# Decoder layer on eight cores: two tiles prepared ahead of the attention loop instead of four, and a ring of two score pairs

## The chip, the cores and the metric

One Trainium2 chip runs the program on all 8 of its cores. Each core has a tensor engine (PE, with its weight loads as PEld), a vector engine (DVE), a scalar engine (ACT), GpSimd (POOL) and a sync engine (SP) that issues DMAs. Every core works on its own eighth of the batch and none talks to another. The metric is the device time of the slowest core in microseconds; a profiled execution also gives the span of each core, from its first to its last instruction.

## The reference

A post-norm decoder layer over 64 sequences of 64 tokens with 256 channels:

```
x = LN(x + attn(x));  x = LN(x + xattn(x, ctx));  x = LN(x + ffn(x))
attn:   qk = where(allowed, -1e9, ...); out = softmax(qk) v; return out Wo + bo
xattn:  q, k, v = W{q,k,v} applied over the 64 positions + bias; rotary on q and k
        scores = q k^T / sqrt(8) over 256 x 256 channels, 8 heads; softmax; Wo + bo
ffn:    h = gelu(silu(bitlinear(x, w1, b1))); LN(h, ln_g, ln_b); bitlinear(h, w2, b2)
```

With 64 positions every place of the first attention is masked alike, so that it is a mean of the values of each sequence. `bitlinear` normalises a row, quantises it to 8 bits and multiplies with ternary weights.

## The kernel before

A core holds 8 sequences as 4 tiles of 128 rows (two sequences each) by 256 channels. Each engine has its own list of instructions, written out by hand; semaphores order the lists against each other. The program has three stages.

**Preparation.** Per tile: the means of x over each sequence (`means`, L633), these through the value weights (`mean_values`, L646), the result spread and multiplied with Wo (`attend_mean`, L657), plus x and its bias (`first_sum`, L1012), the first norm (tokens, L1020), the q projection (`project_q`, L680) and rotation on DVE (`rotate_q`). From ctx come k (`project_k`, L666) and v (`project_v`, L673). q and k are each split into two halves of 16 bits, by DVE for tile 0 and by POOL (`split_k`, `split_q`) for the others, and SP copies the halves with four DMAs for q and four for k into stacks of 32 rows (`q_stack`, `k_stack`, L292) that the score matmuls read. `sum_bounds` and `judge` decide per tile, or for tiles 2 and 3 together, whether the exponents stay small (`wild`). Tile 0 has its own small loads; tiles 1 to 3 share the "rest" loads, and their means and values are made together.

**The attention loop.** A tile has 4 sets of 4 heads. Per set `score_set` (L707) writes two pairs of score banks of 2 KB a partition each, ACT takes the exponential of a pair (`exp`, L498, 128x1024, 32 in all), and `weigh` (L724) multiplies with the values. PE does `score_set(s)`, then some early filling work, then `weigh(s-1)`, then some late filling work (`fill`). With three pairs of score banks `exp(n)` releases the bank of pair n+3. Per tile ACT copies two weighed halves (`keep_o`, L504), PE turns them (`turn_o`, L737, and `turn_back`, L744), ACT copies again (`keep_rows`, L509), PE projects (`project_out`, L749) and DVE makes the second sum (`second_sum`, L1140).

**The tail.** The feed-forward part of the four tiles: `turn_tokens` (L771), `up` (L787, L789), silu, gelu, norm, quantisation, `turn_hidden`, `down`, the third norm and four stores.

SP issues its DMAs strictly in its list's order: the loads, then the stacks of tiles 0, 1 and 2, nine rows of b1 (`b_rows`, L307), three loads of constants, and only then the stacks of tile 3. A DMA that waits for a semaphore holds up all behind it.

Of the kernel before, what the change touches and what calls it, by code (L numbers as in the profile page):

```python
# [42 lines left out]
SCORE_PAIRS = 3  # L43
# [7 lines left out]
JUDGED = ((0,), (1,), tuple(range(2, TILES)))  # L51
# [4 lines left out]
QK_COLS = PICK + PAIRS  # L56


def build(nc, x, ctx_in, attn_w, qk_w, rope, vo_w, bo_attn, w1t, w2t, b1, ln_g, ln_b, b2, out):
    with ExitStack() as stack:  # L60
# [24 lines left out]
        eye16 = sb("eye16", [P, P], F16)  # L85
        bo_attn_s = sb("bo_attn_s", [P, DIM])
# [39 lines left out]
        bound_top = [sb(f"bound_top{g}", [len(tiles), 1]) for g, tiles in enumerate(JUDGED)]  # L126
        wild = [sb(f"wild{g}", [len(tiles), 1], I32) for g, tiles in enumerate(JUDGED)]
# [34 lines left out]

        score = [stack.enter_context(nc.psum_tensor(f"score{i}", [P, 2, 512], F32)) for i in range(SCORE_PAIRS)]
        pv = stack.enter_context(nc.psum_tensor("pv", [P, 2, DIM], F32))
        misc = stack.enter_context(nc.psum_tensor("misc", [P, 512], F32))
        pv_flat = pv[:, :, :].rearrange("p a n -> p (a n)")
# [18 lines left out]
        bo_kept, x_biased = sem("bo_kept"), sem("x_biased")  # L185
# [40 lines left out]
        def if_wild(eng, register, t, general, calm):  # L226

            group = min(t, len(JUDGED) - 1)
            row = t - JUDGED[group][0]
            eng.wait_ge(wild_made, group + 1)  # L230
            eng.reg_load(register, wild[group][row:row + 1, 0:1])
# [5 lines left out]
        REST = TILES - 1  # L237
        GROUPS = ((0,), tuple(range(1, TILES)))

        def k_bank(t):  # L240
            return (score[0][:, 0, :], score[1][:, 0, :], score[2][:, 0, :], pv_flat)[t]

        def v_bank(t):
            return (score[0], score[1], score[2], score[0])[t][:, 1, 0:DIM]

        def attn_bank(t):
            return (misc, score[1][:, 0, :], score[2][:, 0, :], score[2][:, 1, :])[t][:, 0:DIM]
# [14 lines left out]
        def x_bank(t):  # L262
            return (misc[:, :], score[0][:, 0, :], score[1][:, 0, :], misc[:, :])[t]
# [5 lines left out]
        def _(sp):  # L269
            rest = slice(1, TILES)  # L270
            sp.dma_start(x_s[:, 0, :], x[:, 0, :]).then_inc(x_loaded[0], 16)
# [3 lines left out]

            load_attn_w(0)
            sp.dma_start(ctx_s[:, 0, :], ctx_in[:, 0, :]).then_inc(ctx_loaded[0], 16)
            sp.dma_start(qk_w_s[:, :], qk_w).then_inc(qk_w_loaded, 16)
            load_attn_w(1)
            sp.dma_start(bo_attn_s[:, :], bo_attn.partition_broadcast(P)).then_inc(bo_attn_loaded, 16)  # L280
            sp.dma_start(rope_s[:, :, :], rope).then_inc(rope_loaded, 16)
            sp.dma_start(vo_w_s[:, :], vo_w).then_inc(vo_w_loaded, 16)
            sp.dma_start(ctx_s[:, rest, :], ctx_in[:, rest, :]).then_inc(ctx_loaded[1], 16)
            sp.dma_start(x_s[:, rest, :], x[:, rest, :]).then_inc(x_loaded[1], 16)
# [9 lines left out]
            for t in range(TILES):  # L294
                stack_part(k_parts, 0, k_high, t, K_PART, k_stack[t], k_stacked)
                stack_part(k_parts, 1, k_low, t, K_PART, k_stack[t], k_stacked)
                if t == 1:
# [21 lines left out]
        def _(pool):  # L319
# [4 lines left out]
            def add_bo(t):  # L324
                if t < 2:
                    pool.wait_ge(x_loaded[t], 16)
                if t == 0:
                    pool.wait_ge(bo_attn_loaded, 16)
                pool.wait_ge(means_made, min(t, 1) + 1)
# [86 lines left out]
            zero_v(0)  # L416
            zero_v(1)
            add_bo(0)
            zero_v(2)
            zero_v(3)  # L420
            pool.wait_ge(v_zeroed, TILES)
            for t in range(TILES):
                for k in range(2):
                    last = nc.gpsimd.memset(v_of_set(t, k)[:, :, :, 0:1], 1.0)  # L424
                last.then_inc(v_zeroed, 1)
            pool.wait_ge(const_made, 1)
            power(0, var1_made, var1, rstd1, rstd1_made)
            for t in range(1, TILES):
                add_bo(t)
            pool.wait_ge(vo_w_loaded, 16)  # L430
            nc.gpsimd.tensor_scalar(eye16[:, :], eye_s, 1.0, 0.0, ALU.mult, ALU.add).then_inc(eye16_made, 1)
            nc.gpsimd.tensor_scalar(eye_b16[:, :], eye_s, 1.0, 0.0, ALU.mult, ALU.add).then_inc(eye_b16_made, 1)
            split_k(1)
            power(1, var1_made, var1, rstd1, rstd1_made)
            split_k(2)
            split_q(1)
            power(2, var1_made, var1, rstd1, rstd1_made)
            power(3, var1_made, var1, rstd1, rstd1_made)
            split_k(3)
# [28 lines left out]
        def _(act):  # L468
# [12 lines left out]
            def keep_means():  # L481
                act.wait_ge(means_made, 2)
                nc.scalar.copy(mean_t[:, :, 1:TILES, :],
                               pv_flat[:, 0:4 * REST].rearrange("p (m t b) -> p m t b", m=2, b=2)).then_inc(means_kept, 1)

            def keep_mean_values():

                act.wait_ge(vmean_made, 2)
                for c in range(2):
                    values = pv_flat[:, 2 * REST * c:2 * REST * c + 2 * REST].rearrange("p (t b) -> p t b", b=2)  # L490
                    last = nc.scalar.copy(vmean[:, c, 1:TILES, :, :], values.unsqueeze(3).to_broadcast([P, REST, 2, SEQ]))
                last.then_inc(vmean_kept, 1)

            def exp(n):
# [3 lines left out]
                nc.scalar.activation(probs[n % RING][:, :, :], score[n % SCORE_PAIRS][:, :, :], ACT.Exp,  # L498
                                     scale=SCALE).then_inc(exped, 1)

            def keep_o(t, b):
                after(act, pv_done, SETS * t + 2 * b + 2)
                after(act, o_turned, t)
                nc.scalar.copy(o_raw[b][:, :], pv[:, b, :]).then_inc(o_kept, 1)  # L504
# [12 lines left out]
            def silu(t):  # L517
                after(act, up_made, t + 1)
                pair = score[(2, 0, 1, 2)[t]]
# [23 lines left out]
            def keep_hidden(t, half):  # L543

                act.wait_ge(gq_turned, 2 * t + half + 1)
                if t == half == 0:
                    act.wait_ge(const_made, 7)
# [3 lines left out]
            def quantise_hidden(t):  # L551

                act.wait_ge(mulh_made, t + 1)
                act.wait_ge(const_made, 7)
# [6 lines left out]

            keep_v(0)
            keep_k(1)
            keep_means()
            keep_v(1)
            keep_mean_values()
            keep_k(2)
            sum_abs(0, 0)
            keep_v(2)
            keep_k(3)  # L570
            keep_v(3)
            sum_abs(0, 1)
            for t in range(TILES):
                for j in range(SETS):
# [9 lines left out]
                    if t == 2 and j == 0:  # L584
                        keep_o(t - 1, 1)
                    if t == 0 and j >= 2:
                        sum_abs(1, j - 2)
                    if j == 2:
                        keep_o(t, 0)

# [27 lines left out]
        def _(pe):  # L618
# [6 lines left out]

            def means(g):

                pe.wait_ge(x_loaded[g], 16)
                bank = misc[:, :] if g == 0 else pv_flat
                for m in range(2):  # L630
                    for i, t in enumerate(GROUPS[g]):
                        at = 2 * (m * len(GROUPS[g]) + i)
                        last = nc.tensor.matmul(bank[:, at:at + 2], x_s[:, t, P * m:P * m + P], mean_block[:, :],  # L633
# [3 lines left out]
            def mean_values(g):  # L637
# [4 lines left out]
                bank = misc[:, :] if g == 0 else pv_flat  # L642
                n = len(GROUPS[g])
                for c in range(2):
                    for m in range(2):
                        last = nc.tensor.matmul(bank[:, 2 * n * c:2 * n * c + 2 * n], wv_attn[:, m, P * c:P * c + P],  # L646
                                                mean_t[:, m, GROUPS[g][0]:GROUPS[g][0] + n, :],
# [786 lines left out]
```

## Time and profile before

| | |
|---|---|
| listed runs of the kernel before | 119.39, 124.12 and 124.72 us, median 124.12 |
| the profiled execution | 120.68 us, of which the span of the slowest core (core 7) is 118.9 |
| spans of the 8 cores | 108.9 to 118.9 us |
| busy on core 7 | PE 85.6 us (72%), DVE 72.4, ACT 72.0, POOL 51.6 |
| instructions on core 7 | 2115 |

An engine's busy share is a mean over stages with different limits, so the stages are read apart. "Granted clock" is the share of full speed that the tensor engine got in a stretch: 1.00 is 2.4 GHz and 0.50 is 1.2 GHz. A row of a timeline gives start, length, engine, line, operation, output from input, size and count; the bracket at its end says how long the engine had been idle before and what released it. The matmul records of 32-bit operands come as two for one instruction.

### The profile page before, as it was taken

To read this page: it belongs to the slowest core of one execution; us is meant where nothing else is said; L and a number is where in the kernel's file an instruction comes from. 1 tells how busy PE (TensorE), PEld (TensorE's weight loads), DVE (VectorE), ACT (ScalarE), POOL (GpSimd) and SP (SyncE) were. 2 spreads that over 40 slices of the span, in tenths; PEclk is the share of its full clock that TensorE was granted. 3 is DMA by queue.
4 is the path that set the end of the run, shared out by engine and by line. 5 is a ranking of instruction groups with operands and counts; after the bars stand their busy time and mean duration, and the time that the engine had idled before them with its cause. 6 is when DMAs were issued, how large, how long until landed. Compare 5 with 4: busy or idle time off the path is not lost. (4 is left out here: it accounts for less than half of the span.)

```text
span 118.9 us, 2115 instructions; the slowest of 8 cores (108.9 to 118.9 us)
## 1 busy us (share of the span) xinstructions
PE 85.6 (72%) x704; PEld 53.8 (45%) x704; DVE 72.4 (61%) x218; ACT 72.0 (61%) x108; POOL 51.6 (43%) x107
## 2 busy tenths in 40 slices
PE   5999689986589788893099999968199020988300
PEld 5997488852245353531037333544137010766200
DVE  1011969659888320777006972678879487988940
ACT  0000347479799979886058496399934999768000
POOL 6004559524786591236100352055882259721230
PEclk9999999999999999999855599999955965569955
DMA  2799970356631211498300000000000000000130
GB/s 63 119 213 310 297 256 8 89 113 204 194 102 38 67 6 10 64 122 284 104 0 6 0 0 0 6 3 0 0 0 0 0 0 0 0 0 0 48 126 13
DMA packets 8796, 8.52 MB, mean 72 GB/s; under 512 B 2256, under 2 KB 7504, under 8 KB 8528
## 3 DMA queue, kind: packets, MB, share of 16 engines
q1 hardware_dynamic: 8784, 8.36, 27.3%
q8 instruction: 7, 0.11, 0.5%
q14 instruction: 5, 0.04, 0.3%
HBM read 5.72 MB, written 0.52 MB: 53 GB/s over the span
## 5 line engine op out<-in xcount | busy, mean ns | idle before, releaser
L498 ACT ACTIVATE probs<-score 128x1024 f32<-128x1024 f32 x32 | 31.3, 1038 | 8.6 <-PE score L707 8.5
L724 PE MATMUL pv<-probs,v_cols 128*32 128x256 f32 x256 | 19.4, 425 | 2.4 <-ACT o_raw L504 1.3
L624 PE MATMUL score<-ones_mean 128*128 128x128 f32 x56 | 12.9, 395 | 1.4 <-DVE mean_block L1259 1.4
L624 PEld LDWEIGHTS score<-ones_mean 128*128 128x128 f32 x56 | 11.7, 296 | 2.1 <-DVE mean_block L1259 1.4
L724 PEld LDWEIGHTS pv<-probs,v_cols 128*32 128x32 f32 x256 | 7.5, 118 | 10.1 <-issue 4.9
L707 PE MATMUL score<-q_stack,k_stack 32*128 32x256 f16 x128 | 7.5, 297 | 5.2 <-DMA q_stack<-q_parts 4.5
L478 ACT ACT_TABLE_LOAD x1 | 1.3, 1283 | 13.8 <-POOL v_cols L424 13.8
L356 POOL TENSOR_SCALAR u_parts<-u_col 128x3 bf16<-128x3 f32 x4 | 1.1, 286 | 17.5 <-DVE u_col L1171 17.5
L396 POOL TENSOR_TENSOR rstd<-var,minus_half 128x1 f32<-128x1 f32 x8 | 4.6, 570 | 9.6 <-DVE var L1007 9.6
L330 POOL TENSOR_TENSOR x_s<-x_s,bo_attn_s 128x256 f32<-128x256 f32 x4 | 2.8, 724 | 9.2 <-DMA bo_attn_s<-bo_attn 8.1
L816 PE MATMUL misc<-ternary,shared 128*128 128x256 f16 x16 | 2.9, 345 | 5.4 <-ACT shared L548 5.4
L707 PEld LDWEIGHTS score<-q_stack,k_stack 32*128 32x128 f16 x128 | 2.2, 94 | 9.9 <-DMA k_stack<-k_parts 4.9
L522 ACT ACTIVATE w_raw<-score,scale 128x1024 f32<-128x1024 f32 x4 | 4.5, 1117 | 3.5 <-PE score L789 3.4
L400 POOL TENSOR_TENSOR rstd<-var,minus_half 128x2 f32<-128x2 f32 x4 | 2.8, 704 | 8.2 <-DVE var L1148 8.2
L789 PE MATMUL score<-ternary,xq_t 128*128 128x512 f16 x16 | 5.7, 443 | 0.0
L737 PE MATMUL misc<-vo_w_s,o_raw 128*128 128x72 f32 x32 | 5.3, 317 | 0.5 <-DVE y L1140 0.3
L1197 DVE SCALAR_TENSOR_TENSOR w_raw<-hz,rstdh,ln_b_s 128x1024 f32<-128x1024 f32 x4 | 5.1, 1274 | 0.7 <-POOL rstdh L396 0.7
L737 PEld LDWEIGHTS misc<-vo_w_s,o_raw 128*128 128x128 f32 x32 | 4.7, 225 | 1.7 <-ACT o_raw L504 0.8
L1189 DVE SCALAR_TENSOR_TENSOR hz<-w_raw,mean_h,ln_g_s 128x1024 f32<-128x1024 f32 x4 | 5.0, 1282 | 0.6 <-POOL mean_h L378 0.6
L1180 DVE TENSOR_SCALAR xq_t<-misc 128x256 f16<-128x256 f16 x2 | 0.6, 291 | 7.5 <-PE misc L772 7.5
L413 POOL TENSOR_SCALAR w_raw<-w_raw,w_inv 128x1024 f32<-128x1024 f32 x4 | 4.4, 1119 | 1.5 <-DVE w_step L1115 1.5
L1140 DVE SCALAR_TENSOR_TENSOR y<-misc,bo_col,tokens 128x256 f32<-128x256 f32 x4 | 1.9, 482 | 5.1 <-PE misc L749 5.1
(168 smaller groups left out, 212.2 us busy)
## 6 DMA issues: line engine op xcount, KB each, us to landing
w_raw<-w1t SPq DMA_DIRECT2D x1, 1024.0 KB, 10.6
k_stack<-k_parts SPq DMA_DIRECT2D x16, 64.0 KB, 3.0
q_stack<-q_parts SPq DMA_DIRECT2D x16, 64.0 KB, 2.3
w_raw<-w2t SPq DMA_DIRECT2D x1, 1024.0 KB, 6.7
attn_w_s<-attn_w SPq DMA_DIRECT2D x2, 256.0 KB, 5.3
ln_g_s<-ln_g SPq DMA_DIRECT2D x1, 512.0 KB, 8.4
ln_b_s<-ln_b SPq DMA_DIRECT2D x1, 512.0 KB, 9.2
out<-x SPq DMA_DIRECT2D x4, 128.0 KB, 3.3
```

Of the source, the lines that this page charges most:

```text
L396: nc.gpsimd.tensor_tensor(rstd[:, t:t + 1], var[:, t:t + 1], minus_half[:, :], ALU.pow).then_inc(done, 1)
L413: nc.gpsimd.tensor_scalar(raw, raw, w_inv[:, i:i + 1], ROUND32, ALU.mult, ALU.add).then_inc(w_round, 1)
L498: nc.scalar.activation(probs[n % RING][:, :, :], score[n % SCORE_PAIRS][:, :, :], ACT.Exp, scale=SCALE).then_inc(exped, 1)
L522: nc.scalar.activation(hidden[t], pair[:, :, :].rearrange("p a n -> p (a n)"), ACT.Silu, scale=scale1[:, t:t + 1]).then_inc(silu_made, 1)
L624: nc.tensor.matmul(bank[:, 0:P], ones_mean[:, :], ones_mean[:, :], start=True, stop=True)
L707: last = nc.tensor.matmul(bank, k_stack[t][rows, j, keys], q_stack[t][rows, j, :], start=True, stop=True)
L724: last = nc.tensor.matmul(pv[ROWS * i:ROWS * i + ROWS, j // 2, :], v_cols[t][:, half, QUAD * j + i, :], weights, start=(half == 0 and j % ...
L737: last = nc.tensor.matmul(misc[:, at:at + PAIRS // 2 * V_COLS], o_raw[b][:, P * half:P * half + P], used_rows, start=True, stop=True)
L789: last = nc.tensor.matmul(pair[:, half, :], xq_t[t][:, m, :], w1q[:, m, columns], start=False, stop=(m == 1))
L816: last = nc.tensor.matmul(down_bank(t), gq_t[t][:, m, :], w2q[:, m, :], start=(m == 0), stop=(m == KCH - 1))
L1189: nc.vector.scalar_tensor_tensor(hz[t % 2][:, :], hidden[t], mean_h[:, t:t + 1], ln_g_s[:, :], ALU.subtract, ALU.mult).then_inc(hz_made, 1)
L1197: nc.vector.scalar_tensor_tensor(hy[t], hz[t % 2][:, :], rstdh[:, t:t + 1], ln_b_s[:, :], ALU.mult, ALU.add).then_inc(hy_made, 1)
```

## The change

Five things at once.

1. Tiles go in pairs (0, 1) and (2, 3). x and ctx are loaded by pairs; the means, values, first attention and k projection of tiles 2 and 3 and the v of tile 3 move from ahead of the loop into its `fill`. The first tile's q and the second's are projected ahead of the loop.
2. Score pairs in the ring: two instead of three. The third pair's two banks become the second bank of weighed values (`pv[1]`) and a `spare` bank for small results.
3. The bias of the first attention is loaded as one row and spread by a matmul (`spread_bo`) and an ACT copy, instead of a load of 128 equal rows.
4. The four DMAs that stack q of tile 0 are issued by ACT (`stack_first_q`) instead of SP; the b1 rows and the constants are issued by SP behind the stacks of tile 3 instead of ahead of them.
5. `sum_abs` (ACT) and the placing of `total_weights`, `turn_o`, `turn_back`, `project_out` and `turn_tokens` move by some sets; `wild` is judged for each tile alone.

```diff
-SCORE_PAIRS = 3
+RING_SCORES = 2
+GROUPS = ((0, 1), (2, 3))
...
-        pv = stack.enter_context(nc.psum_tensor("pv", [P, 2, DIM], F32))
+        pv_flat = stack.enter_context(nc.psum_tensor("pv", [P, 512], F32))[:, :]
+        spare = score[2][:, 0, :]
+        pv = (pv_flat, score[2][:, 1, :])
...
-                if t == 2:
+                if t == 3:
                     for row in range(PARTS * PARTS):
...
+            def stack_first_q():
+                for part, made in ((0, q_high), (1, q_low)):
+                    act.wait_ge(made, 1)
+                    for slot in range(SLOTS):
+                        if Q_PART[slot] == part:
+                            act.dma_start(q_stack[0][slot::SLOTS, :, :], q_parts[0][:, part, :]).then_inc(q_stacked[0], 16)
...
             keep_v(0)
             keep_k(1)
-            keep_means()
             keep_v(1)
-            keep_mean_values()
             keep_k(2)
-            sum_abs(0, 0)
+            stack_first_q()
             keep_v(2)
-            keep_k(3)
-            keep_v(3)
-            sum_abs(0, 1)
             for t in range(TILES):
                 for j in range(SETS):
                     n = 2 * (SETS * t + j)
                     exp(n)
-                    if t == 2 and j == 0:
+                    if (t, j) == (0, 0):
+                        keep_v(3)
+                    if t > 1 and j == 3:
+                        keep_rows(t - 1)
+                    if (t, j) == (2, 0):
                         keep_rows(0)
-                    elif t > 0 and j == 0:
+                    exp(n + 1)
+                    if t > 0 and j == 0:
                         keep_o(t - 1, 1)
-                    if t > 1 and j == 2:
-                        keep_rows(t - 1)
-                    exp(n + 1)
...
                     if i % 2 == half == 0:
-                        after(pe, exped, u // 2 - SCORE_PAIRS + 1)
+                        after(pe, exped, u // 2 - RING_SCORES + 1)
...
+                if at == (0, 1, False):
                     pe.wait_ge(wild_made, 2)
+                    means(1)
+                if at == (0, 1, True):
+                    pe.wait_ge(v_kept, TILES)
+                    project_k(3)
+                if at == (0, 2, False):
+                    mean_values(1)
+                if at == (0, 3, False):
+                    attend_mean(2)
+                if at == (0, 3, True):
+                    pe.wait_ge(k_kept, 3)
+                    attend_mean(3)
+                if at == (1, 0, True):
                     project_q(2)
-                if (t, j, late) == (0, 3, True):
+                if at == (1, 1, False):
+                    project_q(3)
+                if at == (1, 2, False):
                     pe.wait_ge(q_turned, 3)
-                    project_q(3)
-                if (t, j, late) == (1, 0, True):
-                    pe.wait_ge(q_turned, 4)
+                    sum_bounds(2)
+                if at == (1, 2, True):
+                    pe.wait_ge(wild_made, 3)
                     total_weights()
...
                 if t > 1 and (j, late) == (3, False):
+                    pe.wait_ge(y2_made, t - 1)
                     project_out(t - 1)
+                if at == (3, 3, True):
+                    turn_tokens(1)
```

**Three places as the built programs have them.** On PE, from the last work ahead of the loop to the third set. `score<-q_stack,k_stack` are a set's eight score matmuls, `pv<-probs` a weighing, `bound` a `sum_bounds`. Before:

```order
L666 MATMUL pv<-ctx_s,qk_w_s 128x256 x2
L657 MATMUL score<-attn_w_s,vmean 128x256 x2
L673 MATMUL score<-vo_w_s,ctx_s 128x128 x2
L905 TENSOR_LOAD wild
L906 COMPARE_AND_BRANCH
L707 MATMUL score<-q_stack,k_stack 128x256 x8
L680 MATMUL misc<-tokens,qk_w_s 128x256 x2
L707 MATMUL score<-q_stack,k_stack 128x256 x8
L724 MATMUL pv<-probs,v_cols 32x256 x8
L687 MATMUL misc<-qk_w_s,bound 1x16
L707 MATMUL score<-q_stack,k_stack 128x256 x8
```

And now:

```order
L696 MATMUL misc<-qk_w_s,bound 1x16
L683 MATMUL score<-vo_w_s,ctx_s 128x128 x2
L930 TENSOR_LOAD wild
L931 COMPARE_AND_BRANCH
L714 MATMUL score<-q_stack,k_stack 128x256 x8
L696 MATMUL misc<-qk_w_s,bound 1x16
L683 MATMUL score<-vo_w_s,ctx_s 128x128 x2
L714 MATMUL score<-q_stack,k_stack 128x256 x8
L646 MATMUL misc<-mean_block,x_s 128x2 x4
L731 MATMUL pv<-probs,v_cols 32x256 x8
L676 MATMUL score<-ctx_s,qk_w_s 128x256 x2
L714 MATMUL score<-q_stack,k_stack 128x256 x8
```

Between the v of tile 2 and the first scores PE now has nothing; v of tile 3, the means of tiles 2 and 3 and the k of tile 3 stand in sets 0 and 1.

On ACT, the list ahead of the first exponentials (`probs<-score`); `k_raw<-pv` is the copy of tile 2's k. Now:

```order
L492 COPY bo_attn_s<-score 128x256
L487 COPY v_cols<-score 128x4x4x8 x2
L480 COPY k_raw<-score 128x512
L487 COPY v_cols<-score 128x4x4x8 x2
L480 COPY k_raw<-pv 128x512
L500 DMA q_stack<-q_parts 32x4x256 x4
L487 COPY v_cols<-score 128x4x4x8 x2
L506 ACTIVATE probs<-score 128x1024
```

The four DMAs of q stand behind the k copy of tile 2; before, ACT issued none.

On SP, the stacks of tiles 2 and 3 and the b1 rows. Before, and then now:

```order
L292 DMA q_stack<-q_parts 32x4x256 x4
L307 DMA b_rows<-b_parts 1x128x8 x9
L308 DMA b_s<-b 128x256
L309 DMA ln_g_s<-ln_g 128x1024
L310 DMA ln_b_s<-ln_b 128x1024
L292 DMA k_stack<-k_parts 32x4x256 x4
L292 DMA q_stack<-q_parts 32x4x256 x4
```

```order
L299 DMA k_stack<-k_parts 32x4x256 x4
L299 DMA q_stack<-q_parts 32x4x256 x4
L316 DMA b_rows<-b_parts 1x128x8 x9
L317 DMA b_s<-b 128x256
L318 DMA ln_g_s<-ln_g 128x1024
L319 DMA ln_b_s<-ln_b 128x1024
```

Nothing stands between the stacks of tile 2 and those of tile 3 any more.

## Rows read from the trace of the kernel before

**Rows 1.** Span and mean granted clock of the slowest core.

```profile
core 7: 118.9 us, clock 0.861
```

**Rows 2.** Timeline of ACT, core 7: two early exponentials, and the end of the last.

```profile
26.27 3.76 ACT L498 ACTIVATE probs<-score 128x1024 f32<-128x1024 f32 x4
30.91 1.94 ACT L498 ACTIVATE probs<-score 128x1024 f32<-128x1024 f32 x2 [0.88 <-PE score L707]
...
71.58 1.28 ACT L591 ACT_TABLE_LOAD   x1
```

**Rows 3.** Timeline of ACT, core 1: the first exponentials and the end of the last.

```profile
25.70 2.85 ACT L498 ACTIVATE probs<-score 128x1024 f32<-128x1024 f32 x3
...
63.91 1.28 ACT L591 ACT_TABLE_LOAD   x1
```

**Rows 4.** Core 1's loop: length, PE, PEld, DVE, ACT, POOL busy, clock, DMA.

```profile
24.80:63.91 39.11, 33.09 (x432) 16.49 (x432) 27.12 (x89) 35.92 (x49) 20.19 (x37) 1.00 0.33 98
```

**Rows 5.** Timeline of PE, core 7: the scores of set 12 (tile 3's first).

```profile
59.16 0.62 PE L707 MATMUL score<-q_stack,k_stack 32*128 32x256 f16 x8 [4.46 <-DMA q_stack<-q_parts]
```

**Rows 6.** Timeline of SP, core 7: b1's rows, and the q stack of tile 3.

```profile
39.96 6.16 SPq L307 DMA_DIRECT2D b_rows<-b_parts  x9
...
53.89 2.65 SPq L292 DMA_DIRECT2D q_stack<-q_parts  x4
```

**Rows 7.** The page: granted clock in 40 slices of 2.97 us, in tenths.

```profile
PEclk9999999999999999999855599999955965569955
```

**Rows 8.** Timeline of PE, core 7, in the loop: scores, a weighing, a `turn_o`.

```profile
30.48 0.40 PE L707 MATMUL score<-q_stack,k_stack 32*128 32x256 f16 x8
...
36.69 1.07 PE L724 MATMUL pv<-probs,v_cols 128*32 128x256 f32 x16
...
42.02 1.11 PE L737 MATMUL misc<-vo_w_s,o_raw 128*128 128x72 f32 x8
```

**Rows 9.** Timeline of PE, core 0: the v projection of tile 0.

```profile
14.98 0.85 PE L673 MATMUL score<-vo_w_s,ctx_s 128*128 128x128 f32 x4 [2.23 <-DMA vo_w_s<-vo_w]
```

**Rows 10.** A stretch of core 0: length, PE busy (records), granted clock, DMA share, GB/s.

```profile
26.00:28.00 2.00, 2.00 (x7) 0.50 0.35 99
```

**Rows 11.** Timeline of PE, core 7, preparation: one row of each kind of work.

```profile
4.08 0.85 PE L633 MATMUL misc<-mean_block,x_s 128*128 128x2 f32 x4
4.79 1.63 PE L624 MATMUL score<-ones_mean 128*128 128x128 f32 x6
6.21 1.71 PE L646 MATMUL misc<-mean_t,attn_w_s 128*128 128x2 f32 x8
...
17.51 0.61 PE L673 MATMUL score<-vo_w_s,ctx_s 128*128 128x128 f32 x4
17.95 0.95 PE L646 MATMUL pv<-mean_t,attn_w_s 128*128 128x6 f32 x8
18.77 1.11 PE L666 MATMUL score<-ctx_s,qk_w_s 128*128 128x256 f32 x4
```

**Rows 12.** Timeline of DVE, core 7, tile 0: sum, tokens, q's low half.

```profile
13.72 0.42 DVE L1012 TENSOR_TENSOR x<-misc,x_s 128x256 f32<-128x256 f32 x1
...
15.74 0.41 DVE L1020 TENSOR_SCALAR tokens<-x,mv,rstd 128x256 f32<-128x256 f32 x1 [0.22 <-POOL rstd L396]
...
19.59 0.43 DVE L1053 TENSOR_TENSOR q_parts<-q,q_parts 128x256 f16<-128x256 f32 x1
```

**Rows 13.** Timeline of ACT, core 7: the k copy of tile 2.

```profile
19.91 0.59 ACT L471 COPY k_raw<-score 128x512 f32<-128x512 f32 x1
```

**Rows 14.** Timeline of SP, core 7: the four DMAs of tile 0's q.

```profile
19.58 2.42 SPq L292 DMA_DIRECT2D q_stack<-q_parts  x4
```

**Rows 15.** The tile q_stack, core 7, 18 to 30 us: time from issue to landing.

```profile
DMA to landing us min/median/max: 1.9/2.3/3.0
```

**Rows 16.** Timelines of PE and DVE, core 7: the first `up`, the last second sum.

```profile
71.16 0.38 PE L787 MATMUL score<-b_rows,u_t 9*128 9x512 bf16 x1
...
78.67 0.48 DVE L1140 SCALAR_TENSOR_TENSOR y<-misc,bo_col,tokens 128x256 f32<-128x256 f32 x1 [0.42 <-PE misc L749]
```

More of the change, by code:

```diff
@@ L125, in build @@
         top_q, top_k, bound = sb("top_q", [P, TILES]), sb("top_k", [P, TILES]), sb("bound", [P, TILES])
-        bound_top = [sb(f"bound_top{g}", [len(tiles), 1]) for g, tiles in enumerate(JUDGED)]
-        wild = [sb(f"wild{g}", [len(tiles), 1], I32) for g, tiles in enumerate(JUDGED)]
+        bound_top = [sb(f"bound_top{t}", [1, 1]) for t in range(TILES)]
+        wild = [sb(f"wild{t}", [1, 1], I32) for t in range(TILES)]
         row_top = sb("row_top", [P, 2, PAIRS])
@@ L415, in _ @@
             nc.gpsimd.memset(minus_half[:, :], -0.5).then_inc(const_made, 1)
[L416 to L420, printed above, removed]
+            for t in range(TILES):
+                zero_v(t)
             pool.wait_ge(v_zeroed, TILES)
@@ L479, in keep_v, with keep_bo_attn @@
                 last.then_inc(v_kept, 1)
[L481 to L492, printed above, removed]
+            def keep_bo_attn():
+                act.wait_ge(bo_spread, 1)
+                nc.scalar.copy(bo_attn_s[:, :], score[1][:, 0, 0:DIM]).then_inc(bo_attn_kept, 1)
+            def stack_first_q():
[4 more added lines that the diff above has]
+                            act.dma_start(q_stack[0][slot::SLOTS, :, :], q_parts[0][:, part, :]).then_inc(q_stacked[0], 16)
             def exp(n):
@@ L497, in exp @@
                 after(act, pv_done, (n - RING) // 2 + 1)
-                nc.scalar.activation(probs[n % RING][:, :, :], score[n % SCORE_PAIRS][:, :, :], ACT.Exp,
+                nc.scalar.activation(probs[n % RING][:, :, :], score[n % RING_SCORES][:, :, :], ACT.Exp,
                                      scale=SCALE).then_inc(exped, 1)
@@ L518, in silu @@
                 after(act, up_made, t + 1)
-                pair = score[(2, 0, 1, 2)[t]]
+                pair = score[(0, 1, 0, 2)[t]]
                 if t == 2:
@@ L679, in project_q, with sum_bounds @@
                 for i, w in enumerate((wq_s, wqr_s)):
-                    last = nc.tensor.matmul(misc[:, DIM * i:DIM * i + DIM], w, tokens[t][:, :], start=True, stop=True)
+                    last = nc.tensor.matmul(pair_bank(t)[:, DIM * i:DIM * i + DIM], w, tokens[t][:, :], start=True, stop=True)
                 last.then_inc(q_made, 1)
-            def sum_bounds(g):
-                tiles = JUDGED[g]
-                pe.wait_ge(bound_made, tiles[-1] + 1)
-                nc.tensor.matmul(misc[0:len(tiles), 0:PAIRS], bound[:, tiles[0]:tiles[-1] + 1],
+            def sum_bounds(t):
+                pe.wait_ge(bound_made, t + 1)
+                nc.tensor.matmul(bounds_bank(t)[0:1, 0:PAIRS], bound[:, t:t + 1],
                                  qk_w_s[:, PICK:PICK + PAIRS], start=True, stop=True).then_inc(bound_summed, 1)
@@ L775, in up @@
             def up(t):
-                pair = score[(2, 0, 1, 2)[t]]
+                pair = score[(0, 1, 0, 2)[t]]
                 after(pe, xq_t_kept, t + 1)
-                pe.wait_ge(exped, (8 * TILES - 2, 8 * TILES - 1, 8 * TILES, 8 * TILES)[t])
+                pe.wait_ge(exped, (8 * TILES - 1, 8 * TILES, 8 * TILES, 8 * TILES)[t])
                 if t == 0:
@@ L950, in _ @@
             last = TILES - 1
-            idle_bank = score[0][:, 1, :]
+            idle_bank = score[1][:, 1, :]
             up(0)
             weigh(SETS * TILES - 1)
-            turn_tokens(1)
+            pe.wait_ge(xq_t_kept, 2)
             turn_o(last)
```

284 lines of the change are left out of this document (144 added, 140 removed).

## The prediction

> **What bounds the kernel now.** I read the spans of the cores first, then the first and the last exponential on ACT's timeline of two cores, which cuts the span into preparation, loop and tail, and then what ends PE's idle time.
>
> Core 7 is the slowest with 118.9 us [rows 1]. Its exponentials run from 26.27 to 71.58 [rows 2]: 26.3 of preparation, 45.3 of loop, 47.3 of tail. Core 1 runs the same lists from 25.70 to 63.91 [rows 3], a loop of 38.2, with PE busy 33.1 of 39.1 and ACT 35.9 [rows 4]: neither is full there, and ACT is nearer.
>
> The 7.1 us between the two loops are one event. Core 7's PE waits 4.46 us for tile 3's q stack [rows 5], which SP issues only at 53.89, behind nine b1 rows that take 6.16 [rows 6]. After the wait PE has half clock from about 59 to 68 [rows 7]: a set's scores take 0.62 [rows 5] and not 0.40 [rows 8]. Other cores lose as much elsewhere. Core 0's PE waits 2.23 us for the v weights, up to 14.98 [rows 9], and at 26 to 28 us its granted clock is 0.50 [rows 10], so that it may have lasted 13 us or more. A wait of this size on PE costs first itself and then the clock.
>
> **The change part by part.** The sum is made against core 7.
>
> *SP's order.* Tile 3's stacks no longer wait for the b1 rows, so the 4.46 and the half clock behind it go: 45.3 falls to core 1's 38.2. The b1 rows cost nothing where they stand now: their 6.16 us of issuing come behind stacks due by set 12, and only `up(0)`, behind set 15, reads them; the score sets between hide it. Without that cover it would be those 6 us.
>
> *Preparation.* PE's new list by the rows, while its early instructions still run slow on core 7 [rows 11]: seven warm-ups of 0.5 from 1.4 to 4.8; four means at 0.43 to 6.5; two warm-ups to 7.6; mean values 1.7 to 9.3; the bias and two warm-ups to 10.6; `attend_mean` of tiles 0 and 1 with a warm-up between, 1.1 each like k's projection, to 13.2; k of tile 0, a warm-up and v to 15.2. Tokens of tile 0 are ready 2.4 us after the start of its sum [rows 12], at 14.2, so q follows to 16.3; then k, v and q of tile 1 and k of tile 2 at 1.1, 0.6, 1.1, 1.1 to 20.1; bounds and v of tile 2 to 20.9. q's halves came 3.9 us after the tokens [rows 12]; with PE busy for 1 us more they come at 19.1 and wait for ACT, whose list has the k copy of tile 2 ahead of them. That copy, 0.6 [rows 13], ends at 20.7.
>
> The trace of before has no DMA issued by ACT. On SP four such take 2.42 us, 0.6 each [rows 14]; as the nearest row I take that. The last is then issued at 22.5 and lands 2.3 to 3.0 later [rows 15], at 25.3. Scores start at 25.3, exponentials 0.4 later [rows 2, 8], at 25.7: 0.5 gained. The bound on the other side is no issue cost at all, 1.8 earlier. On cores that now wait as core 0 does, v's weights are read about 3 us later in PE's list and the bias is one row instead of 128, so I expect that wait to go on most.
>
> *A new wait.* From 20.9 to 25.3 PE has nothing, 4.4 us: as long as the wait of rows 5, longer than that of rows 9. I expect half clock from the first scores, on nearly all cores.
>
> *The loop.* These move into it on PE [rows 11]: means of tiles 2 and 3 (eight records, like mean values, 0.95), mean values 0.95, two `attend_mean` 2.2, k of tile 3 1.1, v of tile 3 0.6, less q of tile 1, 1.1, plus 0.2 of bounds: 4.9 us. With all of it hidden the loop stays 38.2; with all on the path it is 43.1. I take the upper end and a little more, because of the ring. When the second exponential of a set ends, PE does in order 0.2 of scores, the early filling e, a weighing of 1.0, the late filling l and 0.2 of the next set's scores [rows 8], and ACT starts 0.23 later [rows 2, 8]: 1.63+e+l. ACT is free after two exponentials at 0.94 [rows 2] less their overlap, 1.8, plus its copies. So any filling over some 0.2 to 0.5 us shows in full; the third pair let the early part run a step ahead.
>
> Worked set by set with these durations, from the first scores, at full clock:
> - Tile 0: four scores and three weighings 4.6, filling 5.7, and 1.4 of waiting for the first two exponentials, between which ACT copies v of tile 3: 11.75.
> - Tile 1: 5.6, filling 4.35 (two q, bounds, totals, `turn_o`), and 2.05 of waits: tokens of tile 2 (0.4), the judgement of tile 2 (0.85), the weight step that now stands ahead of `turn_o(0)` (0.5), small ones. ACT's next `keep_o` waits some 1.8 for that `turn_o`, with an exponential behind it: 12.0.
> - Tile 2: 5.6, filling 3.05, that late exponential (1.0), and `project_out(1)`, which waits at the head of set 11 for a copy that ACT now makes after that set's first exponential (1.2): 10.9.
> - Tile 3: the same wait in set 15; up to the last exponential 9.4.
>
> That is 44.05, or 43.6 from the first exponential.
>
> *The clock.* If half clock lasts the 9 us of rows 7, set 2 starts at 9.2 instead of 6.0: 3.2 us. If it lasts 14, it costs 5.1; if it does not come, nothing. I take 3.3 and a loop of 46.9, 1.6 longer than core 7's 45.3.
>
> *The tail.* Before, `up(0)` starts at 71.16, 0.4 ahead of the end of the exponentials, and the last second sum at 78.67 [rows 16], 7.1 after it. Now PE enters `up(0)` 1.2 us after the last exponential, since set 15's `project_out` waited and a weighing and `turn_tokens(1)` follow; the last weighing stands behind it, and the last second sum comes 8.75 after: 1.65 lost. I leave all behind it as it is.
>
> *Sum.* 118.9 - 0.5 + 1.6 + 1.65 = 121.65. Around the span lie 120.68 - 118.9 = 1.8, so 123.4 us. That is 2.3% above the profiled 120.68; the listed median, 124.12, is 2.9% above the same execution, and the three listed runs spread over 4.5%.
>
> **The rivals.**
>
> *Issuing is cheap, or the clock is soon back.* If ACT hands out the four DMAs in next to nothing, the stack lands at 23.5, the gap is 2.6 and the clock may hold. For it: nothing but that ACT is another engine. Against: rows 14, and core 0's clock after 2.23. With the clock kept and 1.8 gained it is 123.4 - 3.3 - 1.8 = 118.3; with the long gap but the clock back within 3 us (1.2 lost), 121.3. Together 118.3 to 122. The Trainium skill (DMA: Bandwidth & Descriptors, Issuing engines are not separate DMA queues) says that starting DMAs from several engines only saves the sequencer's time, which is usually small beside the DMA. By it this rival would be the case; rows 14 and 15 show four issues (2.42) as long as a landing (2.3).
>
> *The moved work hides, and the kernel gets faster.* Place: the loop. Core 1's PE was idle for 6.0 us of it [rows 4], and the moved 4.9 could fill that. For it: the ring binds only where PE is late, and my waits are worked out, not measured. Against: the work comes in four sets in a row, more than their idle time. It decides where the loop, with its clock loss, stays under 41.8. With 39.7 it is 118.9 - 0.5 - 5.6 + 1.65 + 1.8 = 116.2.
>
> *The stack of tile 2 becomes late.* Its q is projected in set 4 instead of set 2; by the list its stack lands 1.7 us before set 8. A slip of 4 us there would give 126.
>
> **How the numbers follow.** Half clock after the gap, with the loop on PE's path, is likeliest: 0.46, 121.5 to 125. Cheap issue or a short clock loss: 0.30, 118.3 to 122. Hidden work: 0.19, 113 to 118.3. A late stack: 0.05, 126. The forecast is 123.4. The range leaves out the lower part of the hidden work and little above: 117 to 126. About 2% is what a measurement of this kernel can tell from no change, so the borders are 118.3 and 123.1: faster 0.21, same 0.35, slower 0.44.
>
> **What would show it.** The gap: PE idle over 3.5 us ahead of the first scores, and 0.62 for a set's scores behind it. Ring and moved work: ACT idle ahead of exponentials in sets 1 to 5, released by PE's scores. SP's order: no wait at set 12. The `keep_o` wait: one idle piece of ACT near 1.8, released by `turn_o(0)`. The tail: the last second sum 8 to 9 us after the last exponential. It would be wrong if ACT's issues are short, if the clock stays at 1.00 after the gap, or if a load makes PE wait in the preparation of one core as on core 0 now, which adds some 7 us there.

## The result: 6.7% slower, and the profile after

The changed kernel takes 127.84 us (median of 10 runs, 127.47 to 130.94) beside 121.52 for the kernel before (10 runs, 118.98 to 125.68). Ratio 1.067, 95% interval 1.062 to 1.073: slower, and 4.4 us above the forecast. The ratio leaves out executions that ran some per cent slower than the others of their kernel; the medians of all lie 5.2% apart.

The spans and mean granted clocks of the fastest and the slowest core; core 7 had 118.9 and 0.861 before [rows 1]:

```profile
core 0: 119.8 us, clock 0.848
...
core 7: 126.4 us, clock 0.778
```

The first exponential and the end of the last one cut the span into preparation, loop and tail, as in [rows 2, 3]. The first pair of rows is ACT's timeline on core 7, the second that of core 0:

```profile
22.30 1.02 ACT L506 ACTIVATE probs<-score 128x1024 f32<-128x1024 f32 x1 [1.39 <-PE score L714]
...
78.99 1.28 ACT L601 ACT_TABLE_LOAD   x1
22.15 1.02 ACT L506 ACTIVATE probs<-score 128x1024 f32<-128x1024 f32 x1 [1.42 <-PE score L714]
...
72.95 1.28 ACT L601 ACT_TABLE_LOAD   x1
```

| us | core 7 before | forecast | core 7 after | median of 8 cores, before | after |
|---|---|---|---|---|---|
| preparation, to the first exponential | 26.3 | 25.7 | 22.3 | 27.1 | 23.4 |
| loop, to the end of the last one | 45.3 | 46.9 | 56.7 | 38.2 | 51.7 |
| tail | 47.3 | 49.0 | 47.4 | 45.8 | 47.4 |
| span | 118.9 | 121.65 | 126.4 | | |

The preparation is 4 us shorter, as a gain of 0.5 had been expected; the loop gives back 11.4 us on core 7 and 13.5 in the median. Here is the loop of both cores as one stretch (length, PE, PEld, DVE, ACT, POOL busy, granted clock, DMA share, GB/s), core 7 first; core 1 before had 39.1 us at 1.00 [rows 4]:

```profile
22.30:78.99 56.69, 50.38 (x439) 26.12 (x443) 24.64 (x87) 38.47 (x53) 20.96 (x40) 0.73 0.22 68
22.15:72.95 50.80, 42.34 (x439) 22.33 (x443) 25.02 (x87) 38.20 (x54) 21.44 (x40) 0.87 0.27 76
```

ACT has 38 us of work on both. PE has 8 us more on core 7 for the same instructions, and the clock says why. Where it falls, the page of core 7 shows in slices of 3.16 us (before in [rows 7]), and the same core's stretches in numbers:

```profile
PEclk9995999555557998555995899999859595558975
```

```profile
24.00:32.00 8.00, 7.09 (x44) 3.83 (x42) 1.21 (x5) 3.47 (x6) 3.21 (x5) 0.50 0.64 205
32.00:40.00 8.00, 8.00 (x60) 4.30 (x53) 2.73 (x8) 6.23 (x9) 1.87 (x4) 0.52 0.00 0
40.00:48.00 8.00, 7.40 (x90) 3.77 (x86) 5.34 (x17) 6.76 (x12) 3.78 (x11) 1.00 0.05 12
48.00:52.00 4.00, 2.40 (x23) 1.73 (x16) 2.11 (x12) 1.42 (x2) 1.19 (x3) 0.74 0.37 107
52.00:60.00 8.00, 8.00 (x54) 4.03 (x54) 1.08 (x4) 4.91 (x7) 4.30 (x4) 0.50 0.21 41
```

Half clock comes three times in core 7's loop: from about the first scores to 40 us, from 50 to 60, and for 3 to 4 us from 67 (the page's slice of 66 to 69). Core 0 has the first for 10 us, not the second, and a short one from 66. All eight cores have the first, 10 us long on six and 17 on cores 4 and 7; six have the second, 3 to 10 us long, in sets 6 to 9; seven have a short last one in sets 11 to 14. Together that is 14 us of the loop on cores 0 and 3, 31 on core 7, and 19 to 20 on the others. PE's timeline on core 7 at the places that matter (the bracket is the wait ahead):

```profile
21.88 0.41 PE L714 MATMUL score<-q_stack,k_stack 32*128 32x256 f16 x8 [2.17 <-DMA q_stack<-q_parts]
...
25.40 0.61 PE L714 MATMUL score<-q_stack,k_stack 32*128 32x256 f16 x4 [0.91 <-ACT probs L506]
...
29.60 2.08 PE L676 MATMUL score<-ctx_s,qk_w_s 128*128 128x256 f32 x4
...
49.85 0.99 PE L761 MATMUL misc<-w_abs,ones_mean 128*128 128x2 f32 x4 [1.60 <-DVE wild L1099]
...
66.58 0.82 PE L755 MATMUL score<-o_rows,vo_w_s 128*128 128x256 f32 x2 [1.16 <-ACT o_rows L517]
67.34 1.94 PE L731 MATMUL score<-probs,v_cols 128*32 128x256 f32 x16
...
78.19 0.67 PE L755 MATMUL score<-o_rows,vo_w_s 128*128 128x256 f32 x2 [1.16 <-ACT o_rows L517]
```

The gap ahead of the first scores is 2.17 us and not 4.4, behind one of 1.02 us (up to 18.86), and set 1 adds 0.91; a k projection then takes 2.08 where it took 1.11 [rows 11]. In set 6 PE waits 1.60 for the judgement of tile 2, and the weights' total behind it already takes 0.99 (0.61 on core 0). In set 11 it waits 1.16 for `project_out`, and the weighing behind it takes 1.94, where it took 1.07 at full clock [rows 8].

### The profile page after: what moved, and what is told of

It is laid out like the page before. It is cut to its first block and busy times, and to the rows that moved or that the text cites. A ratio compares the mean times of both kernels' runs of the same rounds, so it can differ in the third digit from the quotient of the medians.

```text
span 126.4 us, 2116 instructions; the slowest of 8 cores (119.8 to 126.4 us)
## 1 busy us (share of the span) xinstructions
PE 95.0 (75%) x700; PEld 58.0 (46%) x700; DVE 71.8 (57%) x221; ACT 72.0 (57%) x107; POOL 52.8 (42%) x110
## 5 line engine op out<-in xcount | busy, mean ns | idle before, releaser
L714 PE MATMUL score<-q_stack,k_stack 32*128 32x256 f16 x128 | 10.3, 321 | 3.7 <-DMA q_stack<-q_parts 2.2
L731 PE MATMUL score<-probs,v_cols 128*32 128x256 f32 x128 | 12.1, 511 | 0.0
L731 PE MATMUL pv<-probs,v_cols 128*32 128x256 f32 x128 | 10.3, 447 | 0.0
L343 POOL TENSOR_TENSOR k_full<-k_rot 128x256 f32<-128x256 f32 x4 | 3.0, 748 | 11.4 <-DVE k_rot L1046 11.4
L1159 DVE SCALAR_TENSOR_TENSOR y<-score,bo_col,tokens 128x256 f32<-128x256 f32 x4 | 1.9, 483 | 9.5 <-PE score L755 9.5
L634 PEld LDWEIGHTS score<-ones_mean 128*128 128x128 f32 x30 | 6.9, 324 | 0.9 <-issue 0.6
L634 PE MATMUL score<-ones_mean 128*128 128x128 f32 x30 | 7.0, 412 | 0.0
L634 PE MATMUL pv<-ones_mean 128*128 128x128 f32 x26 | 5.8, 378 | 1.5 <-DVE mean_block L1279 1.5
L731 PEld LDWEIGHTS score<-probs,v_cols 128*32 128x32 f32 x128 | 4.2, 138 | 5.7 <-issue 3.9
L634 PEld LDWEIGHTS pv<-ones_mean 128*128 128x128 f32 x26 | 5.2, 276 | 2.1 <-DVE mean_block L1279 1.5
```

The costliest lines, as they stand in the source:

```text
L343: nc.gpsimd.tensor_tensor(k_full[t][:, :], k_rot[0][t % 2][:, :], k_rot[1][t % 2][:, :], ALU.add).then_inc(k_summed, 1)
L634: nc.tensor.matmul(bank[:, 0:P], ones_mean[:, :], ones_mean[:, :], start=True, stop=True)
L714: last = nc.tensor.matmul(bank, k_stack[t][rows, j, keys], q_stack[t][rows, j, :], start=True, stop=True)
L731: last = nc.tensor.matmul(pv[j // 2][ROWS * i:ROWS * i + ROWS, 0:DIM], v_cols[t][:, half, QUAD * j + i, :], weights, start=(half == 0 and ...
```

## The experiments

The open question was what the loop's excess is made of: the clock, the two-pair ring, the moved work, or waits that the new order makes. Loops are compared from the first exponential to the end of the last one. Each total stands beside that of the kernel before, measured along with it. A warm-up is a matmul whose result nobody reads.

**1. Fill the gap ahead of the loop.**

```diff
             project_k(2)
+            pe.wait_ge(v_kept, 2)
+            warm_up(2, score[1][:, 1, :])
             sum_bounds(0)
             project_v(2)
+            warm_up(5, score[1][:, 1, :])
```

> The changed kernel with seven warm-up matmuls more: two ahead of the first bounds sum, five between v of tile 2 and the first scores, where PE waits 1.0 and 2.2 us. They write a bank that nobody reads. Clock theory: the loop is 56.7 us on core 7 and not 46.9 because the half clock that follows this wait lasts 16 us and not 9; with the wait filled the granted clock stays at 1.00 from 20 to 40 us, set 4 starts at about 35 instead of 41 us, and the kernel takes 121.5 to 123.5 us instead of 127.8 (a second half-clock stretch, behind the wait for the judgement of tile 2 near 48 us, stays). List theory: the ring of two pairs and the moved work bind at full clock as much; no more than 2 us are gained, 126 to 128.

The second kernel adds this on DVE:

```diff
             bound_rows(2)
+            judge(2)
             rotate_q(3)
...
             bound_rows(3)
-            judge(2)
```

> As the last one, and on DVE the judgement of tile 2 ahead of the rotation of tile 3's q instead of behind it, so that PE's wait of 1.6 us for it in set 6 goes. Clock theory: the second half-clock stretch (50 to 60 us on core 7) goes too, 1.6 of wait and some 3 of clock; loop 44 to 47 us as worked out for full clock, 116.5 to 119.5 us in all. List theory: only the wait goes, 1 to 2 us less than the last one, and the loop stays over 50 us with the clock at 1.00.

Measured: 130.16 and 130.88 us beside 120.02 for the kernel before. Both theories missed. Nothing was gained, and the reason shows on PE of core 7 in the first kernel:

```profile
24.42 0.41 PE L714 MATMUL score<-q_stack,k_stack 32*128 32x256 f16 x8 [1.27 <-DMA q_stack<-q_parts]
...
27.22 0.39 PE L714 MATMUL score<-q_stack,k_stack 32*128 32x256 f16 x4 [0.90 <-ACT probs L506]
...
31.00 2.08 PE L676 MATMUL score<-ctx_s,qk_w_s 128*128 128x256 f32 x4
```

A warm-up takes some 0.26 us here (ten records, 1.28) and not the 0.5 of the program's start, so 1.27 us of the gap stayed, and the 0.90 of set 1 too. The scores behind the gap still ran at full clock (0.41), but half clock came at 28 us on core 7 and between 25 and 28 on all eight. The loop of core 7 was 55.6. In the second kernel the wait of set 6 was gone, and loops were 48.9 to 57.2: half clock in sets 6 to 9 stayed away on four cores and lasted 7 to 14 us on the other four.

**2. Fill all of it.** The same, with five and twelve warm-ups (into the bank of k's projection, once ACT has copied it), and:

```diff
                     project_v(3)
+                    warm_up(2, pv_flat)
...
                     if i % 2 == half == 0:
+                        if (s, i) == (1, 2):
+                            warm_up(4, pv_flat)
                         after(pe, exped, u // 2 - RING_SCORES + 1)
```

> The changed kernel with 23 more warm-up matmuls: five ahead of the first bounds sum, twelve ahead of the first scores, two behind v of tile 3 and four inside set 1 where its second pair waits for an exponential. In the run that filled only the first gap PE still waited 0.7, 1.3 and 0.9 us between 20 and 27 us, and half clock came all the same, at 28 us. If it is these waits, PE now has none over 0.3 us from 18 to 30 us, the clock stays at 1.00 up to 46 us on all cores, set 4 starts 13 us after the first scores (19 now), and the loop is 47 to 50 us. If half clock comes at 28 us with PE busy throughout, it is something else in the loop's first sets (many short matmuls, all engines at work), and the loop stays at 51 to 56 us.

Measured: 126.9 us beside 118.12, ratio 1.074 (1.039 to 1.110). Core 7 in stretches, and its next long wait:

```profile
18.00:24.00 6.00, 5.33 (x39) 4.60 (x38) 5.33 (x16) 1.70 (x6) 2.90 (x6) 1.00 0.29 79
24.00:32.00 8.00, 8.00 (x78) 6.01 (x77) 2.86 (x11) 4.37 (x8) 4.41 (x8) 1.00 0.73 214
32.00:40.00 8.00, 7.56 (x90) 4.13 (x89) 4.25 (x13) 7.85 (x12) 2.73 (x5) 1.00 0.10 29
...
26.14:72.33 46.19, 40.42 (x451) 21.98 (x453) 24.43 (x86) 37.91 (x54) 20.46 (x39) 0.96 0.29 80
46.87 0.61 PE L763 MATMUL misc<-w_abs,ones_mean 128*128 128x2 f32 x4 [1.60 <-DVE wild L1105]
```

No core has half clock between 12 and 40 us any more, and set 4 starts 12.4 us after the first scores on all of them, where the changed kernel took 15.8 to 19.2. So the first stretch does come from the waits between 18 and 26 us: with all of them filled it is gone. It cost 3.4 to 6.8 us there. Loops are 46.2 to 50.7. The wait of set 6 still stands, with half clock behind it on all eight cores, 3 to 14 us long. The warm-ups are no cure: first exponentials come at 22.1 to 27.0 instead of 21.1 to 24.8.

**3. The ring and the work alone.** This pair of runs is on the old list. First two edits to it:

```diff
-                if t == 2:
+                if t == 3:
                     for row in range(PARTS * PARTS):
```

> The kernel before with one line of the change: the nine b1 rows and the constants behind tile 3's stacks on SP. The wait of 4.46 us at set 12 and the half clock behind it go on cores 6 and 7, whose loops fall to about 38.2. Cores 0, 2 and 5, which lost their time in the preparation, stay at 117 us and set the end: 1 to 2 us faster than before, ratio 0.985 to 1.0. If the rows were in truth needed earlier, a new wait ahead of the first up would take the gain back.

The second also puts the load of `vo_w_s` ahead of those of `bo_attn_s` and `rope_s`.

> As the last one, and the load of the v weights issued ahead of the bias and the rotary tables. Clock theory: PE's waits of 2.2 to 3.6 us for these weights on cores 0, 2 and 5 shrink below 1 us, the half clock in the preparation goes, every core takes 109 to 112 us: 6 to 8 us faster than before, ratio 0.93 to 0.95. Rival: the loads of all cores share one bandwidth, the last of them come as late as now, and the rotary tables or the bias make PE or DVE wait as long: no faster than the last one.

Measured: 118.82 and 118.45 beside 120.02, no difference that these runs can tell. But the wait of [rows 5] is gone, and the loop is within 0.05 us of 37.95 on seven of eight cores in both. In the second the waits only moved: core 7 waited 2.62 for ctx, core 5 2.14 for tokens of tile 0, and half clock in the preparation came on seven cores: no faster, as its rival had it, though no run shows that rival's shared bandwidth. It serves as the base of a two by two:

```diff
-                        after(pe, exped, u // 2 - SCORE_PAIRS + 1)
+                        after(pe, exped, u // 2 - 1)
```

```diff
-                for i, w in enumerate((wq_s, wqr_s)):
+                for i, w in ((0, wq_s), (1, wqr_s)) * (1, 2, 3, 2)[t]:
```

> The kernel before with tile 3's stacks ahead of the b1 rows and the v weights early (loop 37.95 us on seven cores), and a score pair waits for the exponential two pairs back, not three: the ring of two pairs alone, with the banks as they were. By the prediction's formula any filling over 0.2 to 0.5 us shows in full: some seven fillings of 0.7 to 1.1 us give 3 to 4 us, a loop of 41 to 42. Rival (the ring costs nothing without the moved work): 38 to 38.5.

> The same kernel with three pairs, and the q projections of tiles 1, 2 and 3 in the loop are made two, three and two times (the same result), 4.3 us of PE work more in the first four sets: the moved work alone. If PE's idle time hides it, the loop stays within 1 us of 37.95; by the prediction (the sets of the changed kernel have no idle time left) 41 to 42.

> Both at once: two pairs in the ring and 4.3 us of PE work more. If the two add up, 37.95 plus the excess of either run; by the prediction's sum for the changed kernel at full clock 43.6, the nearest this can come to it. If half clock appears in the loop here as well, the cause of the clock's fall is the ring with its small waits and not the gap ahead of the loop.

The loop as one stretch on core 5, in this order: base, ring of two, more work, both.

```profile
31.07:69.02 37.95, 32.25 (x423) 15.83 (x422) 26.77 (x88) 34.91 (x48) 19.75 (x37) 1.00 0.26 69
29.59:69.00 39.41, 33.76 (x421) 16.46 (x420) 26.85 (x88) 35.13 (x49) 19.79 (x37) 1.00 0.27 84
31.43:71.53 40.10, 35.26 (x439) 18.70 (x438) 26.75 (x88) 35.26 (x49) 19.56 (x37) 1.00 0.26 79
31.03:72.57 41.54, 37.07 (x437) 19.39 (x436) 26.85 (x88) 35.49 (x48) 19.62 (x37) 1.00 0.23 64
```

The ring costs 1.46, the added work 2.15, both 3.59: they add up, each well under its forecast. But the added work is less than the 4.3 us of the expectations, which counted each of the four projections with 1.1. Behind another, a projection takes 0.86 more, as tile 1's q shows on core 5, once in the run with the ring alone and then twice in the run with both:

```profile
29.09 1.13 PE L680 MATMUL misc<-tokens,qk_w_s 128*128 128x256 f32 x4
30.54 1.99 PE L680 MATMUL misc<-tokens,qk_w_s 128*128 128x256 f32 x8
```

That is 3.4 us for four, of which 2.15 show: some 40% of the work hides. The totals of these three runs are 120.25, 120.39 and 122.80 us beside 118.12.

With more work, and with both, the clock is 1.00 over the whole loop on all eight cores. With the ring alone four cores fall for a few us (0.96, and 0.88 with a loop of 43.2 on core 1), three of them behind set 1, where PE waits 0.57, 0.54 and 0.43 us in a row:

```profile
31.70 0.41 PE L707 MATMUL score<-q_stack,k_stack 32*128 32x256 f16 x8 [0.57 <-issue]
...
33.70 0.39 PE L707 MATMUL score<-q_stack,k_stack 32*128 32x256 f16 x4 [0.54 <-ACT probs L498]
34.53 0.60 PE L707 MATMUL score<-q_stack,k_stack 32*128 32x256 f16 x4 [0.43 <-ACT probs L498]
```

That is core 7. The other cores have the same three waits to 0.01 us, and five of them keep full clock there. Nor does it take the ring of two: the kernel before has a short stretch of half clock some 5 us into the loop on cores 4 and 6 (from 29.8 and 31.1 us), behind waits of 0.57, 0.52 and 1.0 us that all eight of its cores have. The second q projection that the run with both puts into set 0 takes the 0.54 away and leaves 0.18 of the 0.43, and no core falls in its one profiled execution. So more work on PE does not by itself bring the half clock. That clusters of waits do fits these runs but is not shown by them, since the same waits leave most cores at full clock. Without half clock the ring and the work cost some 3.6 us here.

**4. The waits that the order makes.** The kernel of experiment 2 with `judge(2)` moved as above, and then with:

```diff
+                    if t > 1 and j == 3:
+                        keep_rows(t - 1)
                     exp(n)
                     if (t, j) == (0, 0):
                         keep_v(3)
-                    if t > 1 and j == 3:
-                        keep_rows(t - 1)
```

> The run with 23 more warm-ups, and on DVE the judgement of tile 2 ahead of the rotation of tile 3's q. There the clock was full up to 46 us, PE waited 1.6 us for that judgement in set 6, and half clock followed on six cores, loops of 46.2 (two cores, where it hardly came) to 50.7 us. Wait theory: with the wait gone all eight loops are 44 to 46 us, full clock, spans of 115 to 119, 119 to 121 us in all. Rival (the clock falls in the loop's middle whatever PE waits for): loops spread over 46 to 51 us as before.

> The last one, and on ACT the copy of the weighed rows ahead of the first exponential of sets 11 and 15 instead of behind it. PE's two waits of 1.16 us ahead of the output projection go; the loop is 1.0 to 2.0 us shorter than in the last one, 42.5 to 44.5 at full clock, close to the 43.6 worked out, and the last second sum comes 7.5 us after the last exponential instead of 8.8. Rival (ACT is the bound there): the loop stays within 0.5 us, since the copy now delays both exponentials.

Measured: 127.67 and 125.07 us beside 122.12. The first missed: the wait is gone and half clock still comes behind sets 6 and 7 on all eight cores, loops of 46.4 to 49.4. In the second the projection's waits shrink to 0.24 us, the last second sum comes 7.9 us after the last exponential, and the loops are 44.8 to 49.2, in the median 1.5 us shorter (46.4 after 47.9), as forecast. It also settles the short last stretch: with the wait of 1.16 us in set 11, half clock came right behind it on six cores of the changed kernel, on five in experiment 2 and on all eight of the first run here; with 0.24 it comes there on none, as on core 0:

```profile
62.10 0.67 PE L757 MATMUL score<-o_rows,vo_w_s 128*128 128x256 f32 x2 [0.24 <-ACT o_rows L517]
62.70 1.07 PE L733 MATMUL score<-probs,v_cols 128*32 128x256 f32 x16
```

The stretch behind sets 6 and 7 stays on seven cores of that run, and the loops follow its length: 44.8 us with some 3 us of half clock or none, 46.3 to 46.5 with 7, 49.2 with 14. Cores 0 and 5, as one stretch each:

```profile
24.60:73.84 49.24, 46.31 (x465) 24.62 (x463) 25.31 (x88) 38.12 (x53) 20.47 (x39) 0.86 0.26 74
26.98:71.81 44.83, 40.25 (x465) 21.99 (x463) 25.79 (x88) 37.93 (x53) 20.95 (x39) 1.00 0.30 83
```

Same list, 4.4 us apart by the clock. And the waits just ahead of the fall, on core 0 and then at the same place on core 5:

```profile
45.12 0.39 PE L716 MATMUL score<-q_stack,k_stack 32*128 32x256 f16 x4 [0.30 <-ACT probs L506]
45.98 1.99 PE L745 MATMUL misc<-vo_w_s,o_raw 128*128 128x72 f32 x8 [0.46 <-DVE w_step L1137]
...
47.51 0.39 PE L716 MATMUL score<-q_stack,k_stack 32*128 32x256 f16 x4 [0.31 <-ACT probs L506]
48.35 1.11 PE L745 MATMUL misc<-vo_w_s,o_raw 128*128 128x72 f32 x8 [0.46 <-DVE w_step L1137]
```

They are the same to 0.01 us, as are the other waits since the first scores, and one core falls while the other does not. What tips it there stays open: no run shows a wait that decides it.

**5. Warm-ups on the old list.** The old list with tile 3's stacks first and the v weights early, six warm-ups instead of one ahead of `project_k(1)` and five ahead of `project_q(0)`; then five instead of two ahead of `project_k(0)`.

> The kernel before with tile 3's stacks first and the v weights early, and ten warm-ups more in the preparation: five ahead of k of tile 1 (PE waited up to 2.6 us there for ctx) and five ahead of q of tile 0 (up to 2.1 us for its tokens). Wait theory: the half clock in the preparation goes on all cores, first exponentials at 26 to 29 us instead of 30 to 33, spans of 111 to 114, 113.5 to 116 us in all, ratio 0.95 to 0.97. Rival (the warm-ups, 2.5 us, cost what they save, as in the runs that filled the changed kernel's gap): 117 to 119.

> The kernel of the last run on the old list (stacks of tile 3 first, v weights early, ten warm-ups in the preparation) with three warm-ups more ahead of k of tile 0, where PE waited 1.0 to 2.8 us for the q and k weights on six cores. Wait theory: the half clock at 8 to 14 us goes, first exponentials at 26.5 to 29 us on all cores, spans of 110 to 114, 3 to 5% faster than the kernel before and 8 to 10% than the changed one. Rival (the preparation is bound by the loads, and warm-ups only move the waits): 0 to 1 us slower than the run without the three, within 2% of the kernel before.

Measured: 117.41 us beside 122.12, spans of 110.4 to 115.1; then 118.87 beside 119.80, ratio 0.982 (0.973 to 0.992), spans of 109.1 to 115.0. The gain over the kernel before is small, 1 to 3% by that interval, so that 2% are not shown, and less than the 3 to 5% expected: loops are 38 to 39 us on every core, but core 7's first exponential still came at 30.9.

## Why the prediction was wrong, step by step

**SP's order: right.** PE does not wait at set 12. Alone it takes the loop to 37.95 (38.2 forecast).

**Preparation: right in kind, 3.4 us too late.** The first scores start at 21.88, not 25.3. Four issues by ACT take 2.50 us, as the row of SP had it [rows 14], so the rival of cheap issuing fell; the rule of the Trainium skill that I weighed there (DMA: Bandwidth & Descriptors, Issuing engines are not separate DMA queues: the sequencer's time is usually small beside the DMA) does not hold for these four, each of which lands some 2.0 after its issue. What failed is the place of the issues in time:

```profile
17.88 0.59 ACT L480 COPY k_raw<-pv 128x512 f32<-128x512 f32 x1 [1.24 <-PE pv L676]
17.88 2.50 ACTq L500 DMA_DIRECT2D q_stack<-q_parts  x4
```

PE had k of tile 2 done earlier, so that this copy starts at 17.88 and not 20.1 (2.2 us); the issues run beside the copy, where I put them behind it (0.6); and the first scores start 2.1 us after the start of the last issue, where I took 2.8 (0.7).

**The new wait: there, half as long, and the clock fell all the same.** 2.17 us is close to the 2.23 of [rows 9], which I had read as enough for core 0. My rival let the clock hold with a gap of 2.6. The scores right behind the gap do take 0.41, not the 0.62 that I had named as the sign; the clock falls a little later.

**The loop at full clock: 2 us short, for partly wrong reasons.** I worked out 43.6 us. No core ran this list's loop at full clock; the cores' half clock, below, gives some 45.7, and experiment 4 measured 44.83 without the waits for `judge(2)` and `project_out` and with six warm-ups in the loop. The ring's formula overcharged: seven fillings were to show in full, 3 to 4 us, and the ring costs 1.46. The moved work's 4.9 us, at the 2.15 per 3.4 measured, come to 3.1. Base, ring and work then give 37.95 + 1.46 + 3.1 = 42.5; that the other 3 us are waits of the order is argued and not measured one by one. The judgement of tile 2 cost 1.4 to 1.6 instead of 0.85, since DVE rotates tile 3's q ahead of it; `project_out` 1.16 twice (1.2 forecast); ACT's `keep_o` 2.35 on core 0 (1.8 forecast) and 4.39 on core 7.

**The clock: the step that failed.** I charged one stretch of 9 us, 3.3 us, by [rows 7]. Half clock stood for 14 to 31 us of the loop: the first stretch lasts 10 us on six cores and 17 on two, and I had not charged at all the second one, up to 10 us on six cores, and the short last one on seven. The price of a microsecond was about right: cores 0 and 3, with 13.6 and 13.7 us of half clock, have loops of 50.8 and 50.4, core 7 with 30.7 has 56.7, which is 0.36 us for each, and 3.3 for 9 is 0.37; the other five lie up to 1 us below that line. Followed back to no half clock this gives the 45.7 above, an estimate, and 5 to 11 us lost to the clock. One stretch on one core had given me both the length and the count. On core 7 the loop came out 9.8 us above the forecast. That the total missed by less than half of that is luck: the preparation (3.4) and the tail (1.6) came out below theirs.

**The tail: right in the median, absent on core 7.** 45.8 to 47.4 is 1.6 (1.65 forecast), and the last second sum comes 8.8 us after the last exponential on core 7 (87.80), as forecast. But core 7's tail of before was the longest of all, 47.3, and it is 47.4 now; I had based the sum on it.

**The rivals.** Hidden work falls with the two by two: some 40% of it hides, on a list with no half clock in those loops. The late stack of tile 2 did not come. The chance of slower, 0.44, was the likeliest side, but the range ended at 126, since it held no case in which the clock falls more than once.

## What to carry to other kernels

On an engine that is nearly full, a fall of its clock costs in proportion to how long it lasts (here about a third of a microsecond for each) and can return at the next waits: price it for every place where the new order makes PE wait, as a share of the stage (here 10 to 24% of the loop), and not as one event with the length seen on an idler list. Before work is moved into a loop, ask which wait each piece now follows; the pieces themselves cost some 60% of what they weighed in the two by two, the waits between them and the clock behind them the rest. Filling a gap with dummy matmuls kept the clock here only when all of the cluster was filled, and the first exponential then came 2.5 us later in the median (25.9 after 23.4).

## What the runs showed that was not expected

- Two cores with one list and the same waits to 0.01 us differ by 4.4 us in the loop, by the granted clock (0.86 and 1.00).
- The clock can fall some microseconds behind a wait: with 1.27 us of waiting at 24.4 and 0.90 at 27.2 (experiment 1, core 7), the scores behind each still took 0.41 and 0.39, and half clock came at 27.8 (a weighing took 1.93).
- With the ring alone, three cores fell to half clock behind three waits of about half a microsecond in a row, and five with the same waits did not fall there. The Trainium skill (TensorE: Matmul & The Clock Gate, A second HAM failure mode: psum-queue depth-cycling) tells of a kernel whose short idle pieces between groups of matmuls made the clock go back and forth; those three cores agree, as their clock went down and up once there, the other five do not.
- DMAs issued by ACT run beside its copy: both start at 17.88.
